# Score tiles of 32 rows, band copies spread over the pairs, smaller clears and a later convolution sum in a four-stage vision kernel

## The chip, the cores and the metric

The kernel runs on one core of one Trainium2 chip. The metric is the device time of the whole program in microseconds (us). The core has a matrix engine (TensorE, PE in the rows; PEld is its weight load), VectorE (DVE), ScalarE (ACT), GpSimd (POOL), SyncE (SP, which issues most transfers), and 16 DMA engines.

## The reference, cut to what matters

The input is 32 images of 56 by 56 positions with 64 channels. Four blocks follow one another, each as `x = x + block(groupnorm(x))`:

```python
# block 0: attention in windows of 7 x 7 = 49 tokens, 4 heads of 16 channels
attn = jnp.einsum('whqd,whkd->whqk', q, k) * hd ** (-0.5)
attn = jax.nn.softmax(attn + rel_bias[None], axis=-1)
out = jnp.einsum('whqk,whkd->whqd', attn, v)     # then a projection
# block 1: a 3 x 3 convolution 64 -> 64, then a 64 x 64 matrix
# block 2: a linear map to q, ctx and 4 gates; three depthwise convolutions
#   (3x3, 5x5, 7x7) one after another with gelu; gated sum; matrix; layernorm; matrix
# block 3: nearest of 512 code vectors, added to x
```

## The kernel before

Two images share the 128 partitions (64 channels each) and are called a pair; there are 16 pairs, `T = 16`. The program has four parts, one after another, with a barrier between them.

1. **Setup** (lines 148 to 355): weights are loaded, masks and the folded convolution weights are made. The depthwise filters go to DRAM as `taps_d`.
2. **Attention part** (lines 360 to 1000): block 0, block 1, and the linear map to the depthwise input (`ctx_d`, `gates`). A pair is done in 8 rows of windows (r = 0 to 7), each of 8 windows for two images. The convolution and the context map of pair t-1 run inside the rows of pair t. All pairs but 0, 1 and 15 are a hardware loop.
3. **Depthwise part** (lines 1007 to 1306): 64 channels, each as matrix products with banded matrices `mats`, read from `bands_d`.
4. **Last part** (lines 1312 to 1835): gating, layer norm, code search and gather.

Each engine follows its own program, written out by hand with semaphores, strictly in order. In iteration r of a pair TensorE does: `scores` of the next row for windows 0 to 3, `turn` (transposes of the probabilities of this row) for half of the windows, `project` of the row before, `scores` for windows 4 to 7, the other half of `turn`, `values` (of the next row), `weigh` (probabilities times values), the first 6 products of a convolution chunk, `qk` (queries and keys two rows ahead, from `xw`), the remaining 21 products. Row 4 of a pair has two chunks, rows 0 and 7 have none but the context map. VectorE does `convolved` (adds the chunk that has just ended), `biased` (adds the position bias to the scores out of PSUM and takes maxima), `into_stream` (adds the projection), `values` (masks v), `window_row` (writes `xw`), statistics, and `sums`. GpSimd subtracts maxima, splits the convolution input (`x_lo`), and divides. ScalarE copies transposes, takes exponentials, and turns queries and keys into `q_diag` and `k_heads`.

Scores are made per window: `q_diag` (128 x 98, the two images' queries in a block diagonal) is the stationary operand and `k_heads` (128 x 196, the keys four times, masked to one head each) the moving one. Two PSUM banks are used in turn, and `s_taken` starts at 2, so that a group of two windows waits only for the group before the last:

```python
for g in groups:
    pe.wait_ge(s_taken, 4 * R + g + 1)
    for e in (0, 1):
        w = 2 * g + e
        ins = pe.matmul(score_bank[g % 2][0:2 * TOK, SC * e:SC * e + SC], q_diag[:, w, :],
                        k_heads[:, w, :, :].rearrange("p h k -> p (h k)"), start=True, stop=True)
```

`weigh` waits for `row_done`, the `into_stream` of the row before, because both use one PSUM bank.

Every banded matrix source `bands_d` is made by 56 copies from DRAM to DRAM (756 KB each, line 502). SyncE issues them in one loop after the first two input loads and before `reload(0)`, which loads pair 2; its later program is `reload(t)`, `store_context(t-1)`, `store_stream(t)` for each pair.

At the start of the depthwise part VectorE clears fifteen buffers whole (lines 1288 to 1295) and then raises `pads_clear`. TensorE, ScalarE and SyncE wait for it; SyncE's first loads of `mats` and `src0` stand behind that wait.

Of the kernel before, what the change touches and what calls it, by code (L numbers as in the profile page):

```python
# [5 lines left out]
F32 = mybir.dt.float32  # L6
# [19 lines left out]
SC = NH * TOK  # L26
CH_ROWS = 8
# [25 lines left out]
def build(nc, a, out):  # L53
# [11 lines left out]
    with ExitStack() as keep:  # L65
# [21 lines left out]
        head_mask = sb("head_mask", [128, NH])  # L87
        v_mask = sb("v_mask", [2 * TOK, 2 * NH * HD])
# [17 lines left out]
        k_bias = sb("k_bias", [128, NH])  # L106
        conv_bias = sb("conv_bias", [128, 1])
        out_bias = sb("out_bias", [128, 1])
        rel_raw = sb("rel_raw", [2 * TOK, TOK, NH])
        rel_bias = sb("rel_bias", [2 * TOK, 2, SC])  # L110
# [37 lines left out]
        with ExitStack() as ph:  # L148
# [27 lines left out]
            for half in (0, 1):  # L176
# [18 lines left out]
                for iq in range(WS):  # L195
                    src = bass.AP(a["rel"].tensor, (2 * WS - 1) * iq * NH,
                                  [[NH, WS], [(2 * WS - 1) * NH, WS], [NH, WS], [1, NH]])
                    p = TOK * half + WS * iq
# [7 lines left out]
            def _(pool):  # L206
# [15 lines left out]
                for w in (wq, wk, wv, wproj, w_fq, w_h, w_p_raw, w_ctx):  # L222
                    pool.memset(w[:], 0.0)
                pool.memset(w_conv_hi[:].bitcast(F32), 0.0)
# [74 lines left out]
            def _(v):  # L299
# [29 lines left out]
                link(v.tensor_scalar(k_bias[:], head_mask[:], vec[:, BK:BK + 1], None, ALU.mult))  # L329
                link(v.tensor_scalar(q_bias[:], vec[:, BQ:BQ + 1], float(HD) ** -0.5, None, ALU.mult))  # L330
                for w in (0, 1):
                    link(v.tensor_copy(rel_bias[:, w, :].rearrange("p (h k) -> p h k", h=NH),
                                       rel_raw[:, ::-1, :].rearrange("p k h -> p h k")))
# [26 lines left out]
        with ExitStack() as ph:  # L360
# [9 lines left out]
            q_diag = sb("q_diag", [128, WPR, 2 * TOK], ctx=ph)  # L370
            k_heads = sb("k_heads", [128, WPR, NH, TOK], ctx=ph)
            v_heads = [sb(f"v_heads{i}", [2 * TOK, WPR, 128], ctx=ph) for i in (0, 1)]
            prob = [sb(f"prob{i}", [2 * TOK, WPR, SC], ctx=ph) for i in (0, 1)]
            prob_t = sb("prob_t", [2 * TOK, WPR, 2, 2 * TOK], ctx=ph)
            top = [sb(f"top{i}", [2 * TOK, WPR * NH], ctx=ph) for i in (0, 1)]
            total = [sb(f"total{i}", [2 * TOK, WPR * NH], ctx=ph) for i in (0, 1)]
            inv = [sb(f"inv{i}", [2 * TOK, WPR * NH], ctx=ph) for i in (0, 1)]
# [60 lines left out]
            S0, TAKEN0 = 4, 2  # L438
# [29 lines left out]
            def _(sp):  # L468

                sp.sem_inc(s_done, S0)  # L470
                sp.sem_inc(s_taken, TAKEN0)
# [28 lines left out]
                with sp.Fori(0, HW) as at:  # L500
# [18 lines left out]
            def _(pool):  # L519
# [11 lines left out]
                def rescale(R, b, t=None, pieces=(), n=None):  # L531
# [4 lines left out]
                    for h in (0, 1):  # L536
                        pool.wait_ge(top_ready, 2 * R + h + 1)
                        pool.tensor_tensor(rows[h], rows[h],  # L538
                                           top[b][:, cols[h]].unsqueeze(2).broadcast_to([2 * TOK, HSC, TOK]),
# [107 lines left out]
            def _(pe):  # L647
# [89 lines left out]
                def pair(t, tail, second_pair=False):  # L737
                    last = isinstance(t, int) and t == LAST
                    for r in range(WPR):
                        R, b = row_of(t, r), r % 2  # L740
                        front, ahead = not (last and r == WPR - 1), not (last and r >= WPR - 2)
                        if front:
                            scores(R + 1, (0, 1))
# [1121 lines left out]
```

## Time and profile before

| what | us |
|---|---|
| median of 3 runs | 4861.17 (4860.21 to 4861.74) |
| the profiled execution | 4859.18 |
| its span in the trace | 4857.4 |
| outside of the span (4859.18 - 4857.4) | 1.8 |

The rows below are from that one execution. In a row of a timeline stand the start (us from the span's start), how long the entry takes, engine, line, operation, tiles (out<-in), shapes and count. In brackets stands how long the engine had been idle before it, and what ended that. A float32 product leaves two records, so that x16 are 8 products. A product's entry lasts longer than the distance to the next, since products overlap: the distance is (time of the entry - time of one) / (records - 1). The shape of a product is K*M of the stationary operand, then K x N of the moving one.

### The profile page before, as it was taken

How to read it: one execution, taken by the hardware profiler on the slowest of the kernel's cores; microseconds unless marked ns; L12 is line 12 of the kernel's file. 1: busy time of each engine (PE TensorE's matmuls, PEld its weight loads, DVE VectorE, ACT ScalarE, POOL GpSimd, SP SyncE). 2: the span in 40 equal slices, each digit the busy share in tenths (PEclk: the TensorE clock that was granted, in tenths of full speed). 3: DMA queues.
4: the chain of work that ended last, by engine and by line, in shares of the span. 5: the costliest groups of instructions: out<-in, count | busy, mean ns of one | idle time of the engine just before them, and what ended most of it. 6: DMA issues, size and time to landing. Idle time of an engine off the chain costs nothing. (4 is left out here: it accounts for less than half of the span.)

```text
span 4857.4 us, 88890 instructions
## 1 busy us (share of the span) xinstructions
PE 4168.6 (86%) x28423; PEld 2923.1 (60%) x28423; DVE 3822.7 (79%) x7350; ACT 2295.3 (47%) x4707; POOL 2566.9 (53%) x1687
## 2 busy tenths in 40 slices
PE   2668888989888989899599999995999899899882
PEld 2557777778777777778467777773444444444431
DVE  4658877777778777777478888882999988888893
ACT  1434444444444444444033333333766666666661
POOL 2324444344444443444044444440888888888887
PEclk9889999999999999999799999997999999999996
DMA  7961211011111110111365555554444634534522
GB/s 135 181 111 44 44 44 44 29 30 44 31 44 44 44 44 32 27 44 18 64 165 164 160 163 163 164 148 77 65 65 58 98 58 62 93 58 68 88 32 44
DMA packets 740882, 375.29 MB, mean 77 GB/s; under 512 B 672364, under 2 KB 708204, under 8 KB 734172
## 3 DMA queue, kind: packets, MB, share of 16 engines
q1 hardware_dynamic: 627612, 344.97, 31.6%
q0 software_dynamic: 112896, 25.74, 6.1%
q8 instruction: 186, 3.05, 0.3%
q14 instruction: 188, 1.54, 0.1%
HBM read 230.45 MB, written 155.13 MB: 79 GB/s over the span
## 5 line engine op out<-in xcount | busy, mean ns | idle before, releaser
L1718 POOL DMA_INDIRECT y_out<-code_rows_d,code x768 | 1186.7, 1545 | 347.7 <-issue 209.6
L538 POOL TENSOR_TENSOR prob<-prob,top 98x784 f32<-98x784 f32 x256 | 384.8, 1503 | 696.6 <-DVE top L832 696.6
L546 POOL TENSOR_TENSOR prob<-prob,inv 98x784 f32<-98x784 f32 x256 | 381.7, 1512 | 350.3 <-DVE inv L853 350.3
L1143 PE MATMUL psum<-lev_hi,mats 112*112 112x480 f32 (+1 forms) x1792 | 557.7, 393 | 0.4 <-DVE lev_lo L1248 0.3
L601 ACT ACTIVATE prob_t<-psum 98x392 f32<-98x392 f32 x512 | 227.8, 494 | 684.6 <-PE psum L685 684.5
L1808 DVE MAX8 best<-psum 128x8 f32<-128x512 f32 x784 | 501.5, 680 | 61.1 <-PE psum L1522 48.5
L1812 DVE FIND_INDEX8 code<-best,psum 128x8 uint32<-128x512 f32 x784 | 531.7, 690 | 0.0
L663 PE MATMUL psum<-k_heads,q_diag 128*98 128x196 f32 x2048 | 399.7, 340 | 145.0 <-DVE prob L826 57.3
L1519 PE MATMUL psum<-codes,x_s 64*128 64x512 f32 x1536 | 456.8, 671 | 50.2 <-DVE code L1812 27.3
L721 PE MATMUL psum<-x_hi,w_conv_hi 128*128 128x448 f32 x1008 | 419.3, 416 | 67.5 <-POOL x_lo L528 62.2
L663 PEld LDWEIGHTS psum<-k_heads,q_diag 128*98 128x98 f32 x2048 | 343.3, 170 | 214.3 <-issue 117.0
L1185 ACT ACTIVATE gel<-psum 112x448 f32<-112x448 f32 (+1 forms) x384 | 212.6, 554 | 515.5 <-PE psum L1143 444.3
L826 DVE TENSOR_TENSOR prob<-psum,rel_bias 98x392 f32<-98x392 f32 x512 | 284.6, 563 | 157.7 <-PE psum L663 141.7
L721 PE MATMUL psum<-x_lo,w_conv_hi 128*128 128x448 f32 x1008 | 380.9, 378 | 0.0
L721 PE MATMUL psum<-x_hi,w_conv_lo 128*128 128x448 f32 x1008 | 380.0, 377 | 0.0
L1143 PEld LDWEIGHTS psum<-lev_hi,mats 112*112 112x112 f32 x1792 | 310.4, 176 | 88.8 <-DMA mats<-bands_d 1.6
L1143 PE MATMUL psum<-lev_lo,mats 112*112 112x480 f32 (+1 forms) x896 | 350.0, 391 | 0.0
L879 DVE SCALAR_TENSOR_TENSOR x<-psum,conv_bias,x 128x448 f32 (+1 forms) x112 | 76.5, 683 | 331.2 <-PE psum L721 330.5
L583 ACT ACTIVATE q_diag<-psum,q_bias 64x392 f32<-64x392 f32 x256 | 150.7, 589 | 356.6 <-PE psum L654 354.9
L1248 DVE TENSOR_TENSOR lev_lo<-gel,lev_hi 112x448 fp32r<-112x448 f32 x256 | 243.4, 970 | 84.0 <-ACT lev_hi L1187 84.0
L587 ACT ACTIVATE k_heads<-psum,k_bias,head_mask 128x392 f32<-128x392 f32 x512 | 306.5, 681 | 1.7
L1666 ACT ACTIVATE x_s<-x,norm 128x128 f32<-128x128 f32 (+1 forms) x400 | 274.8, 687 | 9.8 <-DVE norm L1797 9.7
(209 smaller groups left out, 9255.8 us busy)
## 6 DMA issues: line engine op xcount, KB each, us to landing
bands_d<-taps_d SPq DMA_DIRECT2D x56, 756.0 KB, 10.9
ctx_d<-ctx_t SPq DMA_DIRECT2D x16, 1904.0 KB, 14.6
gated_d<-total SPq DMA_DIRECT2D x64, 420.0 KB, 3.6
x_in<-in_x SPq DMA_DIRECT2D x16, 1568.0 KB, 7.6
resid_d<-x SPq DMA_DIRECT2D x16, 1568.0 KB, 5.8
mats<-bands_d SPq DMA_DIRECT2D x128, 196.0 KB
g_in<-gated_d SPq DMA_DIRECT2D x64, 392.0 KB
x_in<-resid_d SPq DMA_DIRECT2D x16, 1568.0 KB, 9.1
```

The costliest lines, as they stand in the source:

```text
L538: pool.tensor_tensor(rows[h], rows[h], top[b][:, cols[h]].unsqueeze(2).broadcast_to([2 * TOK, HSC, TOK]), ALU.subtract).then_inc(less_top, 1)
L546: pool.tensor_tensor(rows[h], rows[h], inv[b][:, cols[h]].unsqueeze(2).broadcast_to([2 * TOK, HSC, TOK]), ALU.mult).then_inc(prob_ready, 1)
L587: ins = act.activation(k_heads[:, :, h, :], qkv_bank[1][:, 0:ROWPOS].rearrange("p (w n) -> p w n", n=TOK), ACT.Identity, bias=k_bias[:, h: ...
L663: ins = pe.matmul(score_bank[g % 2][0:2 * TOK, SC * e:SC * e + SC], q_diag[:, w, :], k_heads[:, w, :, :].rearrange("p h k -> p (h k)"), st ...
L721: ins = pe.matmul(tail_bank[:, 0:CH], w[:, tap, :], src[:, CH_ROWS * c + dy:CH_ROWS * c + dy + CH_ROWS, dx:dx + HW], start=(i == 0), stop= ...
L826: v.tensor_tensor(prob[b][:, 2 * g:2 * g + 2, :], score_bank[g % 2][0:2 * TOK, 0:2 * SC].rearrange("p (w c) -> p w c", w=2), rel_bias[:], ...
L1143: ins = pe.matmul(result, mats[l][b][:, part, o, :], x, start=(o == 0 and n == 0), stop=(o == NMAT[l] - 1 and n == 2))
L1519: pe.matmul(vq_bank[b][m], x_s[q][p, :], codes[p, :], start=True, stop=False)
L1666: act.activation(x_s[j % RING][:, 0:n], src, ACT.Identity, bias=norm4[:, o, 1:2], scale=norm4[:, o, 0:1])
L1718: pool.indirect_dma_start(out=y_out[:, o, m, j, :], out_offset=None, in_=code_rows_d[:, :], in_offset=bass.IndirectOffsetOnAxis(ap=code[:, ...
L1808: v.max(best[b][m][:], vq_bank[b][m]).then_inc(best_ready[m], 1)
L1812: ins = v.max_index(code[:, o, j, m, :], best[b][m][:], vq_bank[b][m])
```

## The change

It has four parts.

- **Scores.** `q_diag` becomes `q_all` (one activation in place of two halves), `k_heads` keeps two "places" in place of four heads (two activations in place of four): of each group of 32 channels, which hold two heads, one is masked out. A window takes four products, each with K = 32 (rows 32n to 32n+31), M = 49 and N = 98. Image 1's queries go to partitions 64 to 112, so that score and probability tiles have 113 partitions (`QP`) in place of 98, and the transposes have N = 113. All four windows of a half are written before `s_done` rises; `s_taken` starts at 1, so that each half waits until VectorE has read the half before.
- **Band copies.** The loop of 56 is gone. Four are issued for each of the pairs 0 to 13, after `store_context` and before `store_stream`.
- **Clears of the depthwise part.** Only borders are cleared: 5 elements' columns first (`edges_clear`, for which the loads into those buffers wait), then 18 small strips (`pads_clear`). The first `mats` loads wait for neither.
- **Convolution sum.** `convolved` of the chunk that ended in the row before comes after `biased` and `into_stream`, still before `values`.

Small edits go with these: `rel_raw` is cleared by GpSimd in the setup, `place_mask` is one more small VectorE instruction there, and the attention part clears two score banks in place of `q_diag`. The diff, cut to its core:

```diff
@@ scalar: qk
-                    act.wait_ge(s_done, 4 * R + S0)
-                    for half in (0, 1):
-                        p = slice(C * half, C * half + C)
-                        act.activation(q_diag[p, :, TOK * half:TOK * half + TOK],
-                                       qkv_bank[0][p, 0:ROWPOS].rearrange("p (w n) -> p w n", n=TOK), ACT.Identity,
-                                       bias=q_bias[p, :], scale=float(HD) ** -0.5)
-                    for h in range(NH):
-                        ins = act.activation(k_heads[:, :, h, :],
+                    act.wait_ge(s_done, 2 * R + S0)
+                    act.activation(q_all[:], qkv_bank[0][:, 0:ROWPOS].rearrange("p (w n) -> p w n", n=TOK), ACT.Identity,
+                                   bias=q_bias[:], scale=float(HD) ** -0.5)
+                    for place in (0, 1):
+                        ins = act.activation(k_heads[:, :, place, :],
                                              qkv_bank[1][:, 0:ROWPOS].rearrange("p (w n) -> p w n", n=TOK), ACT.Identity,
-                                             bias=k_bias[:, h:h + 1], scale=head_mask[:, h:h + 1])
+                                             bias=k_bias[:, place:place + 1], scale=place_mask[:, place:place + 1])
@@ tensor: scores
-                def scores(R, groups=range(4)):
+                def scores(R, half):
 
                     pe.wait_ge(qk_ready, R + 1)
-                    for g in groups:
-                        pe.wait_ge(s_taken, 4 * R + g + 1)
-                        for e in (0, 1):
-                            w = 2 * g + e
-                            ins = pe.matmul(score_bank[g % 2][0:2 * TOK, SC * e:SC * e + SC], q_diag[:, w, :],
-                                            k_heads[:, w, :, :].rearrange("p h k -> p (h k)"), start=True, stop=True)
-                        ins.then_inc(s_done, 1)
+                    pe.wait_ge(s_taken, 2 * R + half + 1)
+                    for e in range(HWIN):
+                        w = HWIN * half + e
+                        for n in range(4):
+                            image, hp = divmod(n, 2)
+                            p = slice(32 * n, 32 * n + 32)
+                            ins = pe.matmul(score_bank[hp][C * image:C * image + TOK, 2 * TOK * e:2 * TOK * e + 2 * TOK],
+                                            q_all[p, w, :], k_heads[p, w, :, :].rearrange("p h k -> p (h k)"),
+                                            start=True, stop=True)
+                    ins.then_inc(s_done, 1)
@@ tensor: turn
-                                ins = pe.transpose(turn_bank[g % 2][0:2 * TOK, 2 * TOK * n:2 * TOK * n + 2 * TOK],
+                                ins = pe.transpose(turn_bank[g % 2][0:2 * TOK, 128 * n:128 * n + QP],
                                                    prob[b][:, 2 * g + e, 2 * TOK * hp:2 * TOK * hp + 2 * TOK],
-                                                   ident[0:2 * TOK, 0:2 * TOK])
+                                                   ident[0:QP, 0:QP])
@@ vector: biased
-                    for g in range(4):
-                        v.wait_ge(s_done, 4 * R + g + 1 + S0)
-                        v.tensor_tensor(prob[b][:, 2 * g:2 * g + 2, :],
-                                        score_bank[g % 2][0:2 * TOK, 0:2 * SC].rearrange("p (w c) -> p w c", w=2),
-                                        rel_bias[:], ALU.add).then_inc(s_taken, 1)
+                    for h in (0, 1):
+                        v.wait_ge(s_done, 2 * R + h + 1 + S0)
+                        rows = prob[b][:, HWIN * h:HWIN * h + HWIN, :]
+                        for hp in (0, 1):
+                            cols = slice(2 * TOK * hp, 2 * TOK * hp + 2 * TOK)
+                            ins = v.tensor_tensor(rows[:, :, cols],
+                                                  score_bank[hp][0:QP, 0:2 * SC].rearrange("p (w c) -> p w c", w=HWIN),
+                                                  rel_bias[:, cols].unsqueeze(1).broadcast_to([QP, HWIN, 2 * TOK]), ALU.add)
+                        ins.then_inc(s_taken, 1)
@@ vector: pair
-                        if ended is not None:
-                            convolved(t - 1, ended)
                         if front:
                             biased(R + 1, 1 - b)
                         if back:
                             into_stream(*row)
+                        if ended is not None:
+                            convolved(t - 1, ended)
@@ vector: start of the attention part
-                v.memset(q_diag[:], 0.0)
+                for scores in score_bank:
+                    v.memset(scores, 0.0)
@@ sync, attention part
-                with sp.Fori(0, HW) as at:
+                def shift_bands(at):
                     src = taps_d.rearrange("c h r z -> (c h r) z")[:, bass.ds(at, HW)].rearrange("(c r) z -> c r z", c=C)
                     sp.dma_start(bands_d[:, bass.ds(HW - 1 - at, 1), :, :, :].rearrange("c w h r z -> c (w h r) z"), src)\
                       .then_inc(bands_stored, 16)
                 reload(0)
+                for m in range(4):
+                    shift_bands(m)
                 store_stream(0)
                 with sp.Fori(1, T - 2) as t:
                     reload(t)
                     store_context(t - 1)
+                    for m in range(4):
+                        shift_bands(4 * t + m)
                     store_stream(t)
@@ sync, depthwise part
-                sp.wait_ge(pads_clear, 1)
                 for k in (0, 1):
                     load_mats(k, k, 0)
+                    if k == 0:
+                        sp.wait_ge(edges_clear, 1)
                     load_input(k, k)
@@ vector, start of the depthwise part
                 for b in (0, 1):
+                    v.memset(src0[b][:, 0, 0:1], 0.0)
+                    v.memset(moved[b][:, 0, 0:1], 0.0)
+                v.memset(late_gates[:, 0, 0, 0:1], 0.0).then_inc(edges_clear, 1)
+                for b in (0, 1):
                     for l in (1, 2):
-                        v.memset(lev_hi[l][b][:].bitcast(F32), 0.0)
-                        v.memset(lev_lo[l][b][:].bitcast(F32), 0.0)
-                    v.memset(src0[b][:], 0.0)
-                    v.memset(acc[b][:], 0.0)
-                    v.memset(moved[b][:], 0.0)
-                v.memset(late_gates[:], 0.0).then_inc(pads_clear, 1)
+                        for lev in (lev_hi, lev_lo):
+                            v.memset(lev[l][b][:, :, 0:PADJ].bitcast(F32), 0.0)
+                            v.memset(lev[l][b][:, :, PADJ + RP:JP].bitcast(F32), 0.0)
+                    ins = v.memset(acc[b][:, :, RP:RQ], 0.0)
+                ins.then_inc(pads_clear, 1)
```

## Rows read from the trace of the kernel before

**Rows 1.** The page's first part: busy us, share of the span, instructions

```profile
PE 4168.6 (86%) x28423; PEld 2923.1 (60%) x28423; DVE 3822.7 (79%) x7350; ACT 2295.3 (47%) x4707; POOL 2566.9 (53%) x1687
```

**Rows 2.** Stretches: length, busy us (records) of each engine, granted clock, DMA share, GB/s

```profile
57.00:409.00 352.00, 223.54 (x2253) 186.52 (x2257) 218.46 (x392) 135.65 (x235) 116.10 (x82) 0.89 0.84 142
409.00:2177.00 1768.00, 1587.79 (x15220) 1355.84 (x15208) 1386.69 (x2690) 809.50 (x1425) 751.87 (x540) 0.96 0.17 39
```

**Rows 3.** Timeline of SyncE's queue from 57 us

```profile
65.58 236.78 SPq L502 DMA_DIRECT2D bands_d<-taps_d  x56
302.63 3.79 SPq L478 DMA_DIRECT2D x_in<-in_x  x1
408.60 0.36 SPq L478 DMA_DIRECT2D x_in<-in_x  x1
```

**Rows 4.** Timelines of VectorE and TensorE, pair 1, rows 2 and 3

```profile
312.94 3.79 DVE L811 BATCH_NORM_STATS2 in_parts<-x_in 128x6 f32<-128x448 f32 x7 [40.66 <-DMA x_in<-in_x]
...
319.49 2.90 PE L663 MATMUL psum<-k_heads,q_diag 128*98 128x196 f32 x8 [41.73 <-DVE prob L826]
```

**Rows 5.** Timeline of 2407 to 2432 us, start of the depthwise part

```profile
2407.66 0.96 DVE L1290 MEMSET lev_hi<- 112x1088 f32 x1 [14.31 <-PEq L360]
...
2423.27 1.66 DVE L1295 MEMSET late_gates<- 112x1920 f32 x1 [0.35 <-issue]
...
2425.78 0.38 SPq L1060 DMA_DIRECT2D src<-ctx_d  x1
...
2430.08 6.29 PE L1138 MATMUL psum<-src,mats 112*112 112x448 f32 x8 [37.94 <-DMA src<-ctx_d]
```

**Rows 6.** Timeline of one row with a convolution chunk (row 6), pair 14

```profile
2162.67 1.49 PE L663 MATMUL psum<-k_heads,q_diag 128*98 128x196 f32 x8
...
2163.99 0.84 PE L685 MATMUL psum<-ident,prob 98*98 98x98 f32 x8
...
2166.22 1.23 DVE L826 TENSOR_TENSOR prob<-psum,rel_bias 98x392 f32<-98x392 f32 x2 [0.45 <-PE psum L663]
...
2167.36 1.91 PE L673 MATMUL psum<-wv,xw 128*98 128x128 f32 x16
...
2168.90 1.28 DVE L840 TENSOR_TENSOR v_heads<-psum,v_mask 98x512 f32<-98x512 f32 x2
...
2169.20 0.92 PE L699 MATMUL psum<-prob_t,v_heads 98*32 98x49 f32 x64
...
2170.10 0.87 DVE L818 TENSOR_SCALAR xw<-x_in,norm 128x392 f32 x2
...
2173.04 1.19 ACT L583 ACTIVATE q_diag<-psum,q_bias 64x392 f32<-64x392 f32 x2 [1.51 <-PE psum L654]
...
2174.24 2.40 ACT L587 ACTIVATE k_heads<-psum,k_bias,head_mask 128x392 f32<-128x392 f32 x4
```

**Rows 7.** Timeline of TensorE in that row, after the weighing

```profile
2170.05 0.48 PE L721 MATMUL psum<-x_hi,w_conv_hi 128*128 128x448 f32 x1
2170.36 0.37 PE L721 MATMUL psum<-x_lo,w_conv_hi 128*128 128x448 f32 x1
```

**Rows 8.** Groups of that row: busy us, mean ns, idle us before

```profile
L879 DVE SCALAR_TENSOR_TENSOR x<-psum,conv_bias,x 128x448 f32 x1 | 0.7, 684 | 2.9 <-PE psum L721 2.9
```

**Rows 9.** Timeline of TensorE in the setup

```profile
41.51 1.22 PE L274 MATMUL psum<-ident,w_conv_raw 64*128 64x64 f32 x9 [41.51 <-DMA gate_bias<-in_bf]
...
43.93 2.18 PE L291 MATMUL psum<-w_mix,ksrc 64*64 64x64 f32 x36
```

**Rows 10.** Timeline of a later convolution row, where GpSimd and VectorE overlap

```profile
2252.22 1.07 POOL L528 TENSOR_TENSOR x_lo<-x_n,x_hi 128x448 fp32r<-128x448 f32 x1
...
2252.32 1.58 DVE L818 TENSOR_SCALAR xw<-x_in,norm 128x392 f32<-128x392 f32 x2
```

**Rows 11.** Timeline of pair 0: TensorE at the start of two rows

```profile
194.25 2.93 PE L663 MATMUL psum<-k_heads,q_diag 128*98 128x196 f32 x8 [3.68 <-ACT k_heads L587]
...
209.39 1.58 PE L663 MATMUL psum<-k_heads,q_diag 128*98 128x196 f32 x8 [3.68 <-ACT k_heads L587]
```

More of the change, by code:

```diff
@@ L26 @@
 SC = NH * TOK
+QP = C + TOK
 CH_ROWS = 8
@@ L105, in build @@
         q_bias = sb("q_bias", [128, 1])
[L106 removed]
+        k_bias = sb("k_bias", [128, 2])
         conv_bias = sb("conv_bias", [128, 1])
         out_bias = sb("out_bias", [128, 1])
[L109 to L110 removed]
+        rel_raw = sb("rel_raw", [QP, TOK, NH])
+        rel_bias = sb("rel_bias", [QP, SC])
         codes = sb("codes", [128, NCODE])
@@ L197, in build @@
                                   [[NH, WS], [(2 * WS - 1) * NH, WS], [NH, WS], [1, NH]])
-                    p = TOK * half + WS * iq
+                    p = C * half + WS * iq
                     load(rel_raw[p:p + WS, :, :].rearrange("p (i j) h -> p i j h", i=WS), src)
@@ L369, in build @@
             xw = [sb(f"xw{i}", [128, WPR, 2, TOK], ctx=ph) for i in (0, 1)]
-            q_diag = sb("q_diag", [128, WPR, 2 * TOK], ctx=ph)
-            k_heads = sb("k_heads", [128, WPR, NH, TOK], ctx=ph)
+            q_all = sb("q_all", [128, WPR, TOK], ctx=ph)
+            k_heads = sb("k_heads", [128, WPR, 2, TOK], ctx=ph)
             v_heads = [sb(f"v_heads{i}", [2 * TOK, WPR, 128], ctx=ph) for i in (0, 1)]
-            prob = [sb(f"prob{i}", [2 * TOK, WPR, SC], ctx=ph) for i in (0, 1)]
+            prob = [sb(f"prob{i}", [QP, WPR, SC], ctx=ph) for i in (0, 1)]
             prob_t = sb("prob_t", [2 * TOK, WPR, 2, 2 * TOK], ctx=ph)
-            top = [sb(f"top{i}", [2 * TOK, WPR * NH], ctx=ph) for i in (0, 1)]
-            total = [sb(f"total{i}", [2 * TOK, WPR * NH], ctx=ph) for i in (0, 1)]
-            inv = [sb(f"inv{i}", [2 * TOK, WPR * NH], ctx=ph) for i in (0, 1)]
+            top = [sb(f"top{i}", [QP, WPR * NH], ctx=ph) for i in (0, 1)]
+            total = [sb(f"total{i}", [QP, WPR * NH], ctx=ph) for i in (0, 1)]
+            inv = [sb(f"inv{i}", [QP, WPR * NH], ctx=ph) for i in (0, 1)]
             att = sb("att", [128, ROWPOS], ctx=ph)
@@ L742, in pair @@
                         if front:
-                            scores(R + 1, (0, 1))
+                            scores(R + 1, 0)
                         if r == 0 and second_pair:
@@ L751, in pair @@
                         if front:
-                            scores(R + 1, (2, 3))
+                            scores(R + 1, 1)
                         turn(R, b, (2, 3))
@@ L777, in _ @@
                 qk(0, 0)
-                scores(0)
+                scores(0, 0)
+                scores(0, 1)
                 values(0, 0)
```

34 lines of the change are left out of this document (18 added, 16 removed).

## The prediction

> **What bounds the kernel now.** I read the page first: TensorE is busy for 86% of the span, VectorE for 79% [rows 1]. An average over four parts decides nothing, so I cut the span into stretches. The change touches the attention part and the start of the depthwise part. In the steady stretch of the attention part (409 to 2177 us) TensorE is busy for 1588 of 1768 us, in the stretch before it (57 to 409) for only 224 of 352 [rows 2]. Then I looked for long waits, by the table of waits and the timelines of VectorE and SyncE, and last laid out single rows of windows.
>
> Three places matter.
> - *A stall of about 41 us.* SyncE issues the 56 band copies from 65.58 for 236.78 us, and only then, at 302.63, the load of pair 2 [rows 3]. VectorE wants that load in pair 1, row 2, for its statistics: it sits idle for 40.66 us, and TensorE for 41.73 us behind it [rows 4].
> - *The start of the depthwise part.* Fifteen clears run from 2407.66 to 2424.93. The first source load is issued at 2425.78 and TensorE starts at 2430.08 [rows 5].
> - *The rows.* A row with a convolution chunk is paced by TensorE: VectorE waits 2.9 us for the chunk's end [rows 8]. A row without one (pair 0, and rows 7 and 0 of the others) is a chain: xw, qk, ScalarE's q_diag and k_heads, scores, bias, values, xw. In pair 0 TensorE idles 3.68 us for k_heads [rows 11].
>
> **The change, part by part.**
>
> *Band copies: -41.7 us.* The load of pair 2 is then issued when pair 0 is through (about 230 us), 40 us before it is wanted. The wait of 40.66 goes, and with it about 1 us of the lower clock after it: half the scores took 2.90 us there, 1.49 elsewhere [rows 4, 6]. SyncE's issue takes 236.78/56 = 4.2 us a copy once the queue is full, so at most 17 us for a pair's four. What stands behind them in that queue is the store of x, wanted over 90 us later, and next the load two pairs ahead, issued at the next pair's first row (408.60 is one such). The copies lie beside rows that hardly use the DMA engines (share 0.17 against 0.84) [rows 2]. Uncovered, they would cost what they cost now.
>
> *Clears: -15.4 us.* VectorE has 23 small instructions in place of 15 large ones. The gap between two large ones is 0.14 to 0.18 us; a small one takes, as the nearest small VectorE entries, 0.1 to 0.25. At 0.3 each the last ends 6.9 us after 2407.66, at 2414.6. The source load can go after 5 of them, at about 2409.2, and needs 4.3 us (2425.78 to 2430.08) [rows 5], so it lands at 2413.5. The later one, the clears, lets TensorE start at 2414.7: 15.4 us earlier. At 0.2 the load would be last (16.6 gained), at 0.4 the clears (13.1).
>
> *Scores, TensorE.* Now 8 records of 196 columns take 1.32 us (2162.67 to 2163.99), 0.165 each [rows 6]: 196 columns pass twice at the upper clock level, 2.4 GHz. New: 32 records of 98 columns for a half, each 0.082 or, with the small distance that rows show, 0.084. What a half costs depends on how many of the four row tiles run at once. If four, 8 x 0.084 = 0.67; if two, 1.34; if one, 2.69. The nearest rows: the 64 records of `weigh` (four column tiles of 32) take 0.92 in all, where one after another 64 x 0.041 = 2.6 would be needed, so four ran at once [rows 6]. In the setup 9 records of 64 columns take 1.22, and 36 of the same length in two diagonal 64 x 64 tiles 2.18: half as long each, and these two write the same bank and come from different rows [rows 9]. Two tiles with different rows and the same columns stand nowhere in the trace. I take four.
>
> Going to small tiles and back has a price, which `weigh` shows. From `values` to `weigh` 1.84 us pass for 16 x 0.108 = 1.73, so 0.11 in. From `weigh` to the convolution 0.85 pass for 16 x 0.043 = 0.69, and the first product is 0.11 longer than the next, so 0.27 out [rows 6, 7]. Together 0.38, twice a row: a half costs 0.67 + 0.38 = 1.05 in place of 1.32.
>
> The Trainium skill ("TensorEngine Tiling (Array Packing)", Tiling Modes, Key Properties) says that changing the tiling mode drains the engine; by that rule, the 0.38 above is its price, and the trace agrees that there is one.
>
> Transposes have N = 113 in place of 98: 15 x 2 / 2.4 GHz = 12.5 ns more, 16 a row, +0.20. So TensorE saves 2 x 0.27 - 0.20 = 0.34 us a row, if nothing else holds it.
>
> *Scores, the others.* Three activations of about 0.60 us in place of six, q_diag 1.19 and k_heads 2.40 [rows 6]: ScalarE has 1.79 us less a row. In rows with a chunk, 21 products hide it; in rows without, it is on the chain. VectorE's work is the same (392 elements four times).
>
> *A row with a chunk, laid out* (0 = old start of the scores, row 6 of pair 14 [rows 6 to 8]). Before, the sum of the chunk started at 0.31 and the bias at 0.91. Now the first half ends at 0.11 + 0.67 and some 0.25 for the last product to pass; the bias starts at 1.03. Its two instructions (1.23) end at 2.26, before TensorE is back for the second half at 2.55, so the single buffer costs nothing here. The second bias starts at 3.46, before at 3.55 (2166.22) with 0.45 idle. Then the chunk's sum (0.6 of distance) stands ahead of `values` and xw: values 6.74 for 6.23, xw done 8.81 for 8.30. `weigh` can't start before `into_stream` ends at 6.23, so TensorE reaches qk at 8.5 and waits until 8.9; before it was there at 8.74. So row 6 gets +0.2, though TensorE has less to do. Rows 2 and 5: there xw (1.58) ran beside GpSimd's x_lo at half speed [rows 10]; 0.5 later it mostly clears it: 0 to +0.1. Row 4, two chunks, hides xw: -0.2. Row 3 starts late, after statistics, with the sum ahead of the bias on the path: -0.4. Rows 0 and 1 hang on VectorE's chain, in which the second bias is 0.17 earlier, but row 1's second half waits for the buffer: 0. Row 7 has xw on the path: +0.5. Sum +0.2 a pair, 14.5 pairs: **+3**. Bounds: TensorE's whole saving reaches the end, -0.34 x 8 x 14.5 = -39; or xw's 0.5 is paid in seven rows of a pair, 0.5 x 7 x 14.5 = +50.
>
> *Rows without a chunk: -25.* Ten rows (pair 0 and the first of pair 1) lose 1.79 and 0.17 from the chain: -19.6. Statistics in rows 2 and 3 take 2 back. About half of the rows start at the lower clock (2.93 for 1.58 [rows 11]) and lose 1 to 1.5 more, together 7. Bounds -15 and -32.
>
> *Setup and clears of the attention part: +1.* Two bank clears in place of one of 784 elements, one small instruction in and one copy out.
>
> **Sum.** -41.7 - 15.4 - 25 + 3 + 1 = -78.1 on 4859.2 (span 4857.4 and 1.8 around it) gives 4781.1. The median of the runs is 2.0 above the profiled execution, so **4783 us**. The last part isn't touched. This kernel's measurement tells about 0.2% (10 us) from no change.
>
> **Rivals.**
> - *Two at a time, ends slower.* If row tiles in one bank exclude each other (products 0 and 2 share one, 1 and 3 the other), a half costs 1.34 + 0.38: 0.67 more than forecast, and both halves lie on the chain bias, values, xw. 1.3 us a row in about 118 rows is +157: **4940**. It decides against the change once a half costs 0.33 us more than forecast (78 / 118 / 2), a group of four 0.125 us in place of 0.084. The setup's diagonal pair speaks against it; nothing in the trace has different rows and the same columns. The Trainium skill states it ("TensorEngine Tiling (Array Packing)", Restrictions and Gotchas, Gotcha 1): row tiles can't access one PSUM bank at the same time. By that rule it is this case; the setup's rows do not agree with it. One at a time would give some 5250.
> - *The sum ahead of values costs every row.* VectorE becomes the pace: +50 in place of +3, **4830**. For it: rows 6 and 7 show it already. Against: VectorE's 2.9 us of idle time, and that in rows 2 and 5 xw gets faster when late.
> - *TensorE's saving comes through*, each row 0.34 shorter: **4741**. Against it: into_stream holds `weigh` at 6.23.
> - *The stall stays.* If the load were held by something else than the copies, +41: 4824. Against it: load and end of the copies are adjacent in the queue [rows 3].
>
> **Chances.** As forecast, 4755 to 4812: 0.66. Sum ahead of values, 4812 to 4850: 0.13. TensorE's saving: 0.05. Stall stays: 0.01. Two at a time 0.10, one at a time 0.02, something else that loses 0.03. The range 4745 to 4850 leaves out some 0.2. Faster 0.85, same 0.02, slower 0.13.
>
> **What would show it.** After: no wait of VectorE for x_in in pair 1; SyncE's band copies in groups of four after each ctx store, none before 230 us; first depthwise product 7 us after the first clear instead of 22. The 32 records of a half in 0.9 us (four at once), 1.6 (two) or 2.9 (one). Rows with a chunk between 14.5 and 15.1 us, a wait of TensorE for xw before qk in row 6, and VectorE's wait for the chunk's end gone. Rows of pair 0 near 12 us, ScalarE's k_heads x2. I am wrong if row tiles exclude each other, or if the drain grows with smaller tiles.

## Result and profile after

| | median us | lowest to highest |
|---|---|---|
| before (4 runs) | 4861.45 | 4860.21 to 4864.04 |
| after (4 runs) | 4775.31 | 4769.12 to 4783.51 |

The ratio is 0.9824, with a 95% interval of 0.9813 to 0.9836: 86 us faster, where 78 were forecast. The profiled execution took 4773.34 us (span 4771.6, mean granted clock 0.947; before 4857.4 and 0.946).

The page's first part, to set beside [rows 1]:

```profile
PE 4114.0 (86%) x34567; PEld 2784.5 (58%) x34567; DVE 3756.4 (79%) x7359; ACT 2060.7 (43%) x4323; POOL 2567.7 (54%) x1688
```

The shares have hardly moved, although six thousand records are new. The stretches say more. Below, the two of [rows 2], cut at the same points of the program: 7.5 us into the first row of pair 2, and where row 7 of pair 14 starts (columns as there):

```profile
57.00:338.30 281.30, 207.62 (x3123) 161.45 (x3123) 213.55 (x393) 102.67 (x181) 116.14 (x82) 0.95 0.14 36
338.30:2104.10 1765.80, 1551.96 (x20107) 1250.71 (x20094) 1341.55 (x2690) 622.12 (x1116) 752.18 (x540) 0.95 0.34 62
```

The first takes 281 us where [rows 2] has 352. The second is as long as before (1766 for 1768) though TensorE has 36 us and ScalarE 187 us less to do in it. Its DMA share is 0.34 for 0.17: there the band copies are now.

SyncE's queue, beside [rows 3]:

```profile
58.58 146.15 SPq L481 DMA_DIRECT2D x_in<-in_x  x3
204.76 17.46 SPq L505 DMA_DIRECT2D bands_d<-taps_d  x4
...
346.53 24.45 SPq L505 DMA_DIRECT2D bands_d<-taps_d  x4
```

The third load, the one of pair 2, goes out just before the first band copy. Both come at about 204 us and not at the 230 that I forecast, because pair 0 was through earlier. No wait of VectorE for x_in is left.

The start of the depthwise part, beside [rows 5]: five small clears, then the rest, the source load, TensorE.

```profile
2335.95 0.06 DVE L1303 MEMSET src<- 112x1 f32 x1 [13.91 <-PEq L363]
...
2336.06 0.06 DVE L1305 MEMSET late_gates<- 112x1 f32 x1
2336.10 0.11 DVE L1309 MEMSET lev_hi<- 112x64 f32 x1
2336.19 0.17 DVE L1310 MEMSET lev_hi<- 112x128 f32 x1
...
2337.25 0.38 SPq L1073 DMA_DIRECT2D src<-ctx_d  x1
...
2337.89 0.11 DVE L1311 MEMSET acc<- 112x64 f32 x1
...
2342.05 1.80 PE L1152 MATMUL psum<-src,mats 112*112 112x448 f32 x2 [21.24 <-DMA src<-ctx_d]
```

TensorE starts 6.10 us after the first clear, before 22.42: 16.3 us. The load is last, not the clears.

A row with a chunk (row 6 of pair 6), TensorE and then VectorE, beside [rows 6, 7]:

```profile
983.04 0.37 PE L729 MATMUL psum<-x_hi,w_conv_lo 128*128 128x448 f32 x1
983.34 0.89 PE L670 MATMUL psum<-k_heads,q_all 32*49 32x98 f32 x32
984.16 0.98 PE L693 MATMUL psum<-ident,prob 113*98 113x113 f32 x8
...
985.74 0.89 PE L670 MATMUL psum<-k_heads,q_all 32*49 32x98 f32 x32
...
989.38 0.93 PE L707 MATMUL psum<-prob_t,v_heads 98*32 98x49 f32 x64
...
991.99 0.93 PE L658 MATMUL psum<-xw,wq 128*128 128x392 f32 x2 [0.22 <-DVE xw L827]
...
997.93 0.30 PE L670 MATMUL psum<-k_heads,q_all 32*49 32x98 f32 x4
```

```profile
984.30 1.04 DVE L838 TENSOR_TENSOR prob<-psum,rel_bias 113x392 f32<-113x392 f32 x2 [3.69 <-PE psum L670]
...
988.66 0.62 DVE L872 SCALAR_TENSOR_TENSOR x<-psum,vec,x_in 128x392 f32 x1
989.20 0.68 DVE L890 SCALAR_TENSOR_TENSOR x<-psum,conv_bias,x 128x448 f32 x1
989.79 1.28 DVE L851 TENSOR_TENSOR v_heads<-psum,v_mask 98x512 f32<-98x512 f32 x2
990.98 0.87 DVE L827 TENSOR_SCALAR xw<-x_in,norm 128x392 f32 x2
```

From one row's first score to the next 14.59 us pass; before it was 14.50. The 32 records of a half take 0.89 us, and TensorE reaches qk before xw is ready. VectorE's wait for the chunk's end ([rows 8]) is gone and has come back ahead of the bias, 3.69 us.

Pair 0, beside [rows 11]; the wait for k_heads has halved:

```profile
161.17 0.89 PE L670 MATMUL psum<-k_heads,q_all 32*49 32x98 f32 x32 [1.82 <-ACT k_heads L591]
```

Where the 85.8 us between the two profiled executions come from, by the starts of rows: 30.3 up to row 1 of pair 1, 42.6 from there to row 7 of pair 14 (the stall, since row 3 of pair 1 takes 15.80 for 58.36; the other rows add up to nothing), -1.2 at the end of the attention part, 16.3 at the depthwise start, -2.2 in the last part.

### The profile page after: what moved, and what is told of

Read it like the earlier page. It is cut to its first block and busy times, and to the rows that moved or that the text cites. A ratio compares the mean times of both kernels' runs of the same rounds, so it can differ in the third digit from the quotient of the medians.

```text
span 4771.6 us, 100067 instructions
## 1 busy us (share of the span) xinstructions
PE 4114.0 (86%) x34567; PEld 2784.5 (58%) x34567; DVE 3756.4 (79%) x7359; ACT 2060.7 (43%) x4323; POOL 2567.7 (54%) x1688
## 5 line engine op out<-in xcount | busy, mean ns | idle before, releaser
L545 POOL TENSOR_TENSOR prob<-prob,top 113x784 f32<-113x784 f32 x256 | 384.9, 1504 | 672.5 <-DVE top L843 672.5
L838 DVE TENSOR_TENSOR prob<-psum,rel_bias 113x392 f32<-113x392 f32 x512 | 265.8, 561 | 456.2 <-PE psum L670 455.5
L553 POOL TENSOR_TENSOR prob<-prob,inv 113x784 f32<-113x784 f32 x256 | 381.7, 1512 | 359.6 <-DVE inv L864 359.6
L670 PE MATMUL psum<-k_heads,q_all 32*49 32x98 f32 x8192 | 244.2, 258 | 86.8 <-issue 35.4
L670 PEld LDWEIGHTS psum<-k_heads,q_all 32*49 32x49 f32 x8192 | 189.6, 125 | 206.7 <-issue 98.7
L693 PE MATMUL psum<-ident,prob 113*98 113x113 f32 x2048 | 260.7, 272 | 8.7 <-DVE gates L917 8.7
L1244 POOL TENSOR_TENSOR part<-gel,late_gates 112x960 f32<-112x960 f32 x64 | 144.4, 2257 | 226.4 <-ACT gel L1199 226.4
L729 PEld LDWEIGHTS psum<-x_hi,w_conv_hi 128*128 128x128 f32 x1008 | 194.9, 193 | 113.1 <-POOL x_lo L535 65.9
```

Of the source, the lines that this page charges most:

```text
L545: pool.tensor_tensor(rows[h], rows[h], top[b][:, cols[h]].unsqueeze(2).broadcast_to([QP, HSC, TOK]), ALU.subtract).then_inc(less_top, 1)
L553: pool.tensor_tensor(rows[h], rows[h], inv[b][:, cols[h]].unsqueeze(2).broadcast_to([QP, HSC, TOK]), ALU.mult).then_inc(prob_ready, 1)
L670: ins = pe.matmul(score_bank[hp][C * image:C * image + TOK, 2 * TOK * e:2 * TOK * e + 2 * TOK], q_all[p, w, :], k_heads[p, w, :, :].rearra ...
L693: ins = pe.transpose(turn_bank[g % 2][0:2 * TOK, 128 * n:128 * n + QP], prob[b][:, 2 * g + e, 2 * TOK * hp:2 * TOK * hp + 2 * TOK], ident[ ...
L729: ins = pe.matmul(tail_bank[:, 0:CH], w[:, tap, :], src[:, CH_ROWS * c + dy:CH_ROWS * c + dy + CH_ROWS, dx:dx + HW], start=(i == 0), stop= ...
L838: ins = v.tensor_tensor(rows[:, :, cols], score_bank[hp][0:QP, 0:2 * SC].rearrange("p (w c) -> p w c", w=HWIN), rel_bias[:, cols].unsqueez ...
```

## Experiments

Each run was compared with the kernel before on its own chip; the medians of before there were 4861.9 to 4865.0. "The changed kernel" is that of the result above, 4775.3.

**Band copies in front again.** `with sp.Fori(0, HW) as at: shift_bands(at)` ahead of `reload(0)`, the groups of four removed; all else as changed.

> Only the band copies are put back in front of the pairs. My theory (the load of pair 2 stands behind 56 band copies in SyncE's queue): VectorE waits about 40 us for x_in again in pair 1, row 2, and the kernel takes 41 to 43 us more than the changed one, about 4817 us. Rival (the load is held by something else, and the gain seen in pair 1 comes from the shorter rows before it): no more than 10 us longer, under 4786.

Measured 4850.01 (4842.38 to 4852.86), ratio to before 0.9973 [0.9964, 0.9983]: 75 us above the changed kernel, not 42. VectorE in pair 1, row 2:

```profile
316.60 3.79 DVE L818 BATCH_NORM_STATS2 in_parts<-x_in 128x6 f32<-128x448 f32 x7 [67.08 <-DMA x_in<-in_x]
```

The statistics start at 316.60, where [rows 4] has 312.94. The load fixes that time, 3.7 us later than before, so rows that are faster only wait 67 us instead of 41. Cause and place were right; the size was wrong, because I had priced this part with the old, slower rows ahead of it.

**The scores alone; the band copies alone.** On the kernel before: (k) the new scores, copies in front, full clears, sum first; (l) only the copies spread.

> The kernel before with the new scores alone: band copies in front, full clears, the sum first. Theory (what the rows of pair 0 save only lengthens the wait for the load of pair 2, as in the run with the band copies in front): VectorE waits about 68 us for x_in instead of 40.66, nothing of the 28 us of the first rows comes through, and what is left is the steady rows, 1.7 us a pair or 22 us: 4840 us. Rival (the parts add up): 28 us more, 4812 us.

> The kernel before with the band copies alone spread over the pairs. Theory (the wait of 40.66 us and about 1 us after it go, and the copies cost nothing where they now stand): 4820 us. Rival (the copies now delay something in the pairs, the store of x or the load after them): more than 4825 us. With the run before it, the two parts alone would then give 42 + 22 us, and together 42 + 22 + 28.

Measured: scores alone 4836.70 (4835.64 to 4838.44), ratio 0.9944 [0.9927, 0.9961], 27 us. Copies alone 4820.09 (4818.53 to 4822.35), ratio 0.9911 [0.9894, 0.9927], 44 us. With the scores alone the wait is longer still:

```profile
316.02 3.79 DVE L818 BATCH_NORM_STATS2 in_parts<-x_in 128x6 f32<-128x448 f32 x7 [78.41 <-DMA x_in<-in_x]
```

I had said 68 us. The load was issued 3.1 us later than before (305.70 for 302.63), and the rows before it came through faster than I took them: row 3 of pair 1 starts at 240.50 for 274.91. So the gain of the first rows exists only when the copies are out of the way: the parts don't add up, they unlock each other.

**Full clears again.** The memsets of whole buffers and SyncE's wait for `pads_clear` put back.

> Only the depthwise buffers' full clears, and SyncE's wait for all of them, are put back. My theory: TensorE starts 22 us after the first clear again instead of 6, so 15 to 16.5 us more than the changed kernel, about 4791 us. Rival (the first products would have had to wait for the mats or the source load anyway, or the later start is caught up within the depthwise part): less than 8 us, under 4784.

Measured 4789.51 (4782.92 to 4799.57), ratio 0.9862 [0.9845, 0.9878]: 14 us above the changed kernel (18 by the two ratios). In its trace TensorE starts 22.31 us after the first clear, for 6.10.

**The sum first again.**

```diff
+                        if ended is not None:
+                            convolved(t - 1, ended)
                         if front:
                             biased(R + 1, 1 - b)
                         if back:
                             into_stream(*row)
-                        if ended is not None:
-                            convolved(t - 1, ended)
```

> Only the convolution's sum is put back ahead of the bias, with the new scores. My theory from the layout of a row: the bias then starts when the sum is through (about 0.9 instead of 0.96), values and xw follow directly, xw is about 0.6 us earlier, TensorE no longer waits for it before qk in rows 6 and 7; the rows in which the chunk ends late (3) lose 0.4. Sum of both between -30 and +5 us, about 4760 us. Rival (the sum ahead of the bias delays the whole chain bias, values, xw in every row, which is what the later place avoids): 0.3 to 0.6 us in each of 87 rows with a chunk ended before, 4800 to 4825 us.

Measured 4745.39 (4738.88 to 4750.15), ratio 0.9763 [0.9747, 0.9780]: 30 us *faster* than the changed kernel. The same row of the same pair there, with its next one 14.11 us later:

```profile
972.85 0.68 DVE L890 SCALAR_TENSOR_TENSOR x<-psum,conv_bias,x 128x448 f32 x1 [3.01 <-PE psum L729]
...
973.59 1.04 DVE L838 TENSOR_TENSOR prob<-psum,rel_bias 113x392 f32<-113x392 f32 x2
...
979.69 0.87 DVE L827 TENSOR_SCALAR xw<-x_in,norm 128x392 f32 x2
...
980.89 0.83 PE L658 MATMUL psum<-xw,wq 128*128 128x392 f32 x2
```

The bias starts 0.96 us after the row's first score with either order (984.30 - 983.34 and 973.59 - 972.63): the sum fits in the time in which VectorE waits for the scores anyway. Behind into_stream it stands ahead of values and xw, and xw ends 0.6 us later, after TensorE is there. Only row 3 loses, 17.4 us for 16.0 on average. There the statistics make the bias late, and TensorE waits for the single buffer, 1.83 us in pair 6:

```profile
925.60 0.90 PE L670 MATMUL psum<-k_heads,q_all 32*49 32x98 f32 x32 [1.83 <-DVE prob L838]
926.43 1.61 PE L693 MATMUL psum<-ident,prob 113*98 113x113 f32 x8
927.83 2.99 PE L681 MATMUL psum<-wv,xw 128*98 128x128 f32 x16
```

The eight transposes take 1.61 us for 0.98 and the sixteen values 2.99 for 1.91. The granted clock of that stretch is 0.61 (first row below), between the upper level (2.4 GHz) and the lower (1.2). In the run with this row's sum late (below), after a wait of 1.17 us, it stays at 1.00 (second row).

```profile
926.40:930.80 4.40, 4.40 (x34) 4.23 (x32) 3.39 (x6) 2.20 (x4) 3.62 (x3) 0.61 0.01 4
```
```profile
917.10:919.90 2.80, 2.80 (x32) 2.52 (x24) 2.75 (x6) 1.88 (x4) 1.97 (x2) 1.00 0.00 0
```

The longer wait by itself costs next to nothing, and it alone does not decide the clock. In pair 11 of the same run the wait is as long, the clock stays at 1.00, and row 3 takes 16.02 us (16.06 in pair 2, likewise):

```profile
1609.40 0.90 PE L670 MATMUL psum<-k_heads,q_all 32*49 32x98 f32 x32 [1.85 <-DVE prob L838]
1610.23 0.98 PE L693 MATMUL psum<-ident,prob 113*98 113x113 f32 x8
1611.05 1.91 PE L681 MATMUL psum<-wv,xw 128*98 128x128 f32 x16
```
```profile
1609.20:1613.80 4.60, 4.31 (x120) 4.00 (x120) 4.52 (x8) 2.21 (x4) 2.81 (x2) 1.00 0.00 0
```

So the 1.4 us of row 3 are the lower clock, which came in 11 of the pairs 2 to 14; with the sum late, as in the changed kernel (waits of 1.23 to 1.25 us in this place), it came in none. Why the other two pairs kept the upper one, no run here shows.

**The old scores with the other three parts.**

> The kernel before with the three other parts of the change (band copies spread, borders only, sum later), the scores in their old form. My theory: the scores gain only in the ten rows of pair 0 and the first of pair 1 (28 us), the steady rows are the same within some 5 us, so 4775 + 28 = 4803 us, and pair 0's rows take 13 to 16.5 us again. Rival 1 (the small tiles pay for the sum's later place in every row, which alone would cost 0.5 us in 87 rows): 4840 us. Rival 2 (the scores' new form costs in rows 0 and 1 as the trace of after shows, 1 us a pair, and gives nothing elsewhere): 4790 us.

Measured 4815.73 (4809.45 to 4819.92), ratio 0.9907 [0.9891, 0.9924]: 40 us above the changed kernel, between what I and rival 1 had said. With the two runs around it this gives all four cases. Mean us from one row's first score to the next, pairs 3 to 14:

| scores, sum | row 6 | row 7 | row 2 | row 5 | row 3 | row 4 | pair |
|---|---|---|---|---|---|---|---|
| old, first (before) | 14.50 | 22.21 | 14.99 | 14.87 | 16.61 | 20.14 | 138.28 |
| old, later | 14.89 | 22.81 | 14.99 | 14.88 | 15.94 | 20.14 | 139.34 |
| new, first | 14.14 | 21.88 | 14.08 | 14.09 | 17.39 | 19.75 | 136.59 |
| new, later (after) | 14.60 | 22.41 | 14.72 | 14.61 | 16.04 | 19.75 | 138.23 |

Rows 0 and 1 together, which the pair holds too, take 34.96, 35.70, 35.26 and 36.12. The new scores give 0.4 in row 6 and 0.8 to 0.9 in rows 2 and 5; the later sum takes 0.5 to 0.6 of that back. Only row 3 is better with it. In the run with the band copies alone a pair is within 0.1 us of the kernel before, so the copies cost the steady rows nothing.

**Two tiles at a time, one at a time.** The same products in other orders: `for e, n in [(e, n) for tiles in ORDER for e in range(HWIN) for n in tiles]`, with ORDER ((0, 1), (2, 3)), then ((0, 2), (1, 3)), then ((0,), (1,), (2,), (3,)).

> The same 16 score products of a half in another order: first tiles of rows 0 to 31 and 32 to 63 in turn for all four windows, then the other two. Only two neighbours can run at once now; these two write the same partitions (0 to 48) of two banks. Theory 1 (row tiles run at once whatever they share): the 32 records of a half take 1.3 to 1.4 us (two at a time) instead of 0.89. If the rival's price of the prediction is right (0.5 to 0.67 us a half, on the chain in each row), 110 to 157 us more, 4885 to 4930 us; if rows hide part of it behind the wait for xw and the projection, 20 to 80 more. Theory 2 (tiles with the same output columns exclude each other): 2.6 us a half, at least twice that cost.

> As the run before, but tiles of rows 0 to 31 and 64 to 95 in turn, then the other two: neighbours now write the same bank, at partitions 0 to 48 and 64 to 112. Theory 1 (sharing a bank costs nothing): the same as the run before, 1.3 to 1.4 us a half, and the same total within 5 us. Theory 2 (row tiles can't use one bank at a time, and the changed kernel gets by because neighbours in its order differ in bank): 2.6 us a half and a total over 100 us above the run before.

> As the two runs before, but all four windows of one tile after the other: at most the hand-over from tile to tile can overlap. Theory: 32 records one after another at 0.082 us, 2.6 us a half, 1.7 more than in the changed kernel; with 118 rows and two halves on the chain up to 400 us, 5180 us. Rival (part of it is hidden behind VectorE's chain): the total rises by clearly less than 3.4 us a row.

| order | us | ratio to before | row 6 |
|---|---|---|---|
| all four in turn (after) | 4775.3 | 0.9824 [0.9813, 0.9836] | 14.60 |
| 0, 1 then 2, 3 | 4847.2 | 0.9970 [0.9960, 0.9979] | 15.34 |
| 0, 2 then 1, 3 | 4844.7 | 0.9966 [0.9952, 0.9980] | 15.35 |
| one after another | 5087.2 | 1.0468 [1.0451, 1.0486] | 16.84 |

A half in each of the three, in the table's order:

```profile
1020.49 1.27 PE L669 MATMUL psum<-k_heads,q_all 32*49 32x98 f32 x32
```
```profile
1034.24 1.27 PE L669 MATMUL psum<-k_heads,q_all 32*49 32x98 f32 x32
```
```profile
1114.74 2.03 PE L669 MATMUL psum<-k_heads,q_all 32*49 32x98 f32 x32
```

An entry merges 32 records; their single starts, in us from the first, say how they overlap. A tile's first record can be told by its length, 0.28 us, where the others take 0.24.

| order | starts of the first records | first records of the next tiles | last record |
|---|---|---|---|
| all four in turn | 0, 0.007, 0.014, 0.020; 0.124, 0.130, 0.136, 0.143; 0.208, ... | with the first | 0.654 |
| 0, 1 then 2, 3 | 0, 0.007; 0.124, 0.130; 0.208, 0.214; 0.296, 0.302; 0.380, 0.385 | 0.392, 0.399 | 1.033 |
| 0, 2 then 1, 3 | 0, 0.006; 0.123, 0.129; 0.207, 0.213; 0.295, 0.301; 0.379, 0.385 | 0.391, 0.398 | 1.032 |
| one after another | 0, 0.124, 0.208, 0.297, 0.380 | 0.386, 0.771, 1.155 | 1.788 |

In every order a tile takes its records about 0.083 us apart (the second 0.124 after the first), its eight in 0.635 from first start to last, and tiles that stand side by side keep step with each other. In the last three orders the next tile (or pair of tiles) begins 0.39 us after the one before, while that one still has three records to start. So the orders differ in when a tile begins and not in how fast it goes: 0.635 + 0.39 for two pairs, 0.635 + 3 x 0.385 for four single tiles.

Neighbours that share a bank (0 and 2) run as fast as neighbours that share output partitions (0 and 1): their records start 0.006 us apart. A half that is 0.38 longer makes row 6 0.74 longer, one that is 1.14 longer makes it 2.24 longer: TensorE's time in the scores is paid in full, twice a row, though TensorE waits for xw later in that row. The scores head both lists, TensorE's and VectorE's chain bias, values, xw, so whichever paces the row, they are on it.

**xw first in row 7.** `window_row` ahead of `chunk_stats` and `averages` at `r == WPR - 1`; with the sum later in (h), and in (j) on top of the run (i) below.

> In row 7 the window row (xw) is made ahead of the last chunk's statistics and averages instead of behind them. Theory: row 7 has xw on the path (TensorE idles 3.84 us there), and xw is about 2 us earlier, so row 7 ends 1 to 2 us earlier and less time passes at the lower clock after the gap; 14 pairs give -10 to -30 us, about 4755 us. Rival: what is saved there is lost again, since the averages, the third norm and context_input come 1.6 us later and rows 0 and 1 hang on these: within 5 us of the changed kernel.

> As the run before, and in row 7 xw ahead of the last chunk's statistics and averages. Theory from the run that did this with the late sum (pair 136.5 instead of 138.2 in its profiled execution, but runs 4754 to 4796 apart): row 7 about 0.7 us longer, row 0 about 1.3 us shorter since TensorE's gap in row 7 falls from 3.8 to 1.7 us and the clock stays up; -10 to -20 us against the run before, 4710 us. Rival (the averages, and with them norm, context_input and rows 0 and 1, come later by as much): the same within 5 us, with a wider spread of the runs.

Neither gave the 10 us or more that I had expected. Measured: h 4771.91, but from 4753.54 to 4796.25, ratio 0.9832 [0.9794, 0.9870], which can't be told from the changed kernel; j 4754.08 (4749.18 to 4756.98), ratio 0.9772 [0.9758, 0.9785], 31 us *slower* than i. Row 7 gets 0.7 longer in both (j 22.54 for i's 21.88), as the rival had it: in h TensorE's wait for xw there falls from 3.84 to 1.71 us, and its waits for x_n, the context map's input, rise from 1.6 to 5.7. Beside row 7 the two differ from their bases in the clock:

```profile
420.00:2064.00 1644.00, 1427.91 (x18890) 1149.90 (x18889) 1266.02 (x2540) 583.81 (x1047) 701.35 (x505) 0.97 0.34 62
```
```profile
420.00:2064.00 1644.00, 1455.28 (x18972) 1185.35 (x18973) 1271.03 (x2542) 584.97 (x1050) 734.11 (x507) 0.93 0.36 62
```

The first is h, the second j: nearly the same work, granted clock 0.97 and 0.93 (i has 0.95 in such a stretch). In j, rows 0 and 1 take 14.6 and 21.4, in h 13.1 and 20.9. What decides which rows get the upper level stays open.

**The sum first, but later in row 3.**

```diff
-                        if ended is not None:
+                        if ended is not None and r != 3:
                             convolved(t - 1, ended)
...
+                        if ended is not None and r == 3:
+                            convolved(t - 1, ended)
```

> The convolution's sum ahead of the bias in every row but row 3, where the statistics of row 2 already make the bias late and the sum stays behind into_stream. Theory (the two places each win in their own rows: 0.5 us in rows 2, 5, 6 and 7 for the early one; in row 3 1.5 us for the late one, since with the early one TensorE waits 1.8 us for the second half's buffer and comes back at the lower clock): rows 2, 5, 6 take 14.1 us and row 3 16.0, pair time 135.2, 13 pairs x 1.5 = 19 us below the run with the sum first everywhere, 4726 us. Rival (row 3's end is set elsewhere, or what it gains is lost in row 4): 4745 us.

Measured 4722.87 (4720.73 to 4725.61), ratio 0.9709 [0.9695, 0.9722]: 22 us below the run with the sum first (26 by the ratios, as the two ran on different chips), 52 below the changed kernel, 142 below before. Row 3 takes 15.97, its scores wait 1.17 us and the values stay at 1.91:

```profile
916.34 0.90 PE L670 MATMUL psum<-k_heads,q_all 32*49 32x98 f32 x32 [1.17 <-DVE prob L838]
917.17 0.98 PE L693 MATMUL psum<-ident,prob 113*98 113x113 f32 x8
917.99 1.91 PE L681 MATMUL psum<-wv,xw 128*98 128x128 f32 x16
```

A pair takes 135.02. The other 0.2 us a pair beyond row 3's 1.4 are in rows 0 and 1 (-0.8 and +0.6), whose granted clock differs from pair to pair.

## Why the prediction was right, and where its steps were off

**Stall, -41.7.** Measured -42.6 in place, and 44 as the only edit. The mechanism is shown by both runs that have the copies in front. What I missed is that this term and the -25 of the first rows depend on each other: that gain is only there because the stall is gone. The sum stayed right, since both parts are in the change; split over the parts it would have been wrong by some 30 us.

**Clears, -15.4.** Measured -16.3 in the profile and 14 by the run with full clears. A small clear takes 0.06 to 0.17 us, and 23 of them 2.1 us from first to last, not the 0.3 each I took; the load is last, issued 1.30 us after the first clear and 4.80 before TensorE's start. I had that as the case of cheap clears (16.6).

**Scores on TensorE, 1.05 a half.** All four row tiles run at once, as forecast: 0.89 us for the entry of a half. The last of the 32 records starts 0.654 us after the first and is 0.24 long; with 0.02 for its own distance that is the 0.67 of the forecast. The change to small tiles and back I had priced a little too high: the turn starts 0.82 after the first score, and that starts 0.30 after the last product of the chunk, where products follow each other at 0.21, so 0.91 for a half with both changes, not 1.05. The prices of the other two cases were too high: I had 1.34 and 2.69 without the last record's passing, and the orders with two and one at a time take 1.27 and 2.03 with it. The 0.082 a record was right; what I had wrong is that tiles follow one another end to end. They overlap, each beginning 0.39 us after the one before. With two at a time the kernel takes 4845 to 4847 us, 0.3% less than before, not 4940. The mechanism of that rival, tiles that exclude each other through a bank, is refuted: tiles 0 and 2 side by side in one bank go as fast as tiles 0 and 1 in two. The Trainium skill ("TensorEngine Tiling (Array Packing)", Restrictions and Gotchas, Gotcha 1) has row tiles unable to use one PSUM bank at the same time; here, for tiles that write different partitions of the bank, the measurement decides against it.

**Steady rows, +3.** Measured -0.05 a pair, so nothing, from two effects of 1.7 and 1.6 us a pair (the table of the four cases) that cancel. The forecast had both, +0.5 for xw behind the sum and -0.34 for TensorE, and got row 6 right to 0.1 us (14.60 for a forecast of 14.70). It was off in the rest: rows 2 and 5 gained 0.26 where I had 0 to +0.1, row 4 0.39 (-0.2 forecast), row 3 0.57 (-0.4); row 7 lost 0.20 (+0.5); rows 0 and 1 together lost 1.2 (0 forecast). That these misses add up to almost what I said is luck.

That 1.2 is the clock's, by the pairs that can be compared. In row 1 the second half does wait 0.57 us for the single score buffer, which I had named and costed at nothing. But where row 0 keeps a granted clock of 1.00, rows 0 and 1 take 33.5 us (12.70 and 20.84, pair 5), for 33.9 before (13.96 and 19.92, pair 5). Before, row 0 had that clock in six of the pairs 3 to 14; after, in one, and in the others the two rows take 35.1 to 37.4. Rows 0 and 1 of pairs 3 and 5 after the change (columns as in [rows 2]):

```profile
467.86:505.23 37.37, 31.57 (x385) 24.98 (x385) 28.12 (x57) 12.96 (x23) 17.39 (x12) 0.83 0.79 127
745.30:778.84 33.54, 27.65 (x387) 21.97 (x387) 28.13 (x57) 12.86 (x23) 17.41 (x12) 0.95 0.86 136
```

The forecast had no term for a clock that changes with the new order. The bias pair was mis-sized too: 1.04 us, not 1.23. With the scores of both banks ready at once its two instructions stand back to back.

**Sum ahead of values as a rival, 4830.** Its mechanism is real in rows 2, 5, 6 and 7 (0.5 to 0.6 us each; with row 3's loss set against it, the run with the sum first is 30 us faster), but it stayed within what the new scores give. I never asked the question beside it, whether the sum's new place is worth having at all. It isn't, except in row 3.

**Rows without a chunk, -25.** Measured -28.5 in the ten rows, within the bounds of 15 and 32. The wait for k_heads fell from 3.68 to 1.82, near the 1.79 of ScalarE's work taken away. The granted clock in these rows rose from 0.89 to 0.95 as well. How the 28.5 divide between the two, no run shows.

**Setup, +1.** The first score is at 88.12 for 89.89, but that is again ScalarE: its wait for k_heads is 3.15 for 5.01, so TensorE is as far as that at 84.97 for 84.88, and the setup cost +0.1. The first score's 1.8 belonged to the term before and I had left it out. The end of the attention part (+1.2) and the last part (+2.2) were forecast at nothing.

## What to carry to other kernels

A part that shortens work ahead of a fixed event (here a load behind a queue of copies) gives nothing until that event moves; price parts together, in the order of the time line, and not each against the old kernel. Before moving an instruction out of the way of a chain, see what the engine does in its old place: work that stands in a wait is free there, and ahead of the next link it is not. And where rows differ, choose the place row by row: the 1.4 us of row 3, a wait there that was followed by a lower clock, brought most of the 22 us that the last version is ahead of the run with the sum first. Last, before reading a per-record price out of a merged entry, look at the single starts: the average of 0.058 us a record with one tile after another (1.79 / 31) hid tiles that each went at 0.083 and overlapped.

## What the runs showed of the hardware

- Row tiles of 32 rows run side by side on TensorE, also two that write different partitions of one PSUM bank (records 0.006 us apart). A tile takes records of 98 columns 0.083 us apart, alone or beside three others.
- Issued one tile after another, the next tile starts 0.39 us after the one before, which has then started five of its eight records: 1.79 us from first start to last for four tiles, 1.03 in pairs, 0.65 all four in turn. So four at once are 2.7 times as fast as one after another, not 4 times.
- Waits of TensorE of 1.83 to 1.86 us in row 3 were followed by a stretch at a lower granted clock in 11 pairs (0.61 over 4.4 us in pair 6; row 3 1.4 us longer) and by 1.00 in two; waits of 1.15 to 1.25 us in the same place by 1.00 in pairs 2 to 14 of two runs.
- Clears of one column take 0.06 us, of 64 columns 0.11, of 128 columns 0.17, and start every 0.03 to 0.13 us.
